# Four-layer graph network: alternating TensorE's three series in the sort, moving scatters, and one compare per edge step

## The edit

A table `numbers` holds the node numbers of every window, so that a one-hot group is one compare of it with the keys; the subtraction of the window's base is gone. In the sort's second phase, TensorE takes one column of `count` for group k+1, one of `at_keys` for group k and one of `turn` for group k+2 in alternation, and ScalarE's copy goes between two snapshots of its group. `edge_messages` no longer adds the scalar part to the message on VectorE: TensorE adds it in PSUM with a second, 64 wide matmul per column. Scatters by target: 90 columns in the first phase of the sort by source, 220 in its second, 130 in `nodes_0`. Scatters by source: 230 in `nodes_0`, 150 in the first `row_sums`, 36 in `n1`, none in the second `row_sums`, where 96 were.

```diff
+            nc.gpsimd.iota(m.numbers[:, :, :], [[P, WX], [1, P]], base=0, channel_multiplier=0, allow_small_or_imprecise_dtypes=True).then_inc(numbered, 1)
...
-                nc.vector.tensor_scalar(rel[b][:, :], key_c[b][:, :], m.base[:, bass.ds(w, 1)], None, ALU.subtract).then_inc(hots.sem, 1)
-                dve.wait_ge(hots.sem, hots.at("rel", k))
                 dve.wait_ge(pe_s.sem, pe_s.at("sum", k - NB))
-                for j in range(J):
-                    ins = nc.vector.tensor_scalar(hot[b][:, j, :], m.iota[:, :], rel[b][:, j:j + 1], None, ALU.is_equal)
-                ins.then_inc(hots.sem, 1)
+                nc.vector.tensor_tensor(hot[b][:, :, :], m.numbers[:, bass.ds(w, 1), :].broadcast_to([P, J, P]),
+                                        key_c[b][:, :].unsqueeze(2).broadcast_to([P, J, P]), ALU.is_equal).then_inc(hots.sem, 1)
...
+                if also:
+                    scatter_pairs(pool, also[0], also[1], m.dma_sem(f"{tag}_a_scattered"))
...
+            @block.gpsimd
+            def _(pool):
+                if also:
+                    scatter_pairs(pool, also[0], also[2], m.dma_sem(f"{tag}_b_scattered"))
...
-                def turn(k, i, b):
-                    pe.wait_ge(copies.sem, copies.at("hot_t", k - 2))
+                def turn(k, b, j):
+                    if j == 0:
+                        pe.wait_ge(copies.sem, copies.at("hot_t", k - 2))
+                    mm = nc.tensor.transpose(turned[b][:, j * P:(j + 1) * P], column_of(hot, k, j), m.ident_b[:, :])
+                    if j == J - 1:
+                        mm.then_inc(turns.sem, 1)
+
+                def count(k, j):
+                    pe.wait_ge(snaps.sem, snaps.at(f"snap{j}", k))
+                    nc.tensor.matmul(run_ps[:, 0:WX], column_of(hot, k, j), column_of(high, k, j), start=False, stop=True,
+                                     skip_group_check=True).then_inc(hists.sem, 1)
+
+                def at_keys(k, b, j):
+                    if j == 0:
+                        pe.wait_ge(copies.sem, copies.at("hot_t", k))
+                        pe.wait_ge(snaps.sem, snaps.at(f"snap{J - 1}", k))
+                        pe.wait_ge(picks.sem, picks.at("picked", k - 2))
+                    mm = nc.tensor.matmul(at[b][:, j * WX:(j + 1) * WX], hot_t[b][:, j, :], run[b][:, j, :], start=True, stop=True)
+                    if j == J - 1:
+                        mm.then_inc(ats.sem, 1)
+
+                def turn_first(k, i, b):
                     for j in range(J):
-                        mm = nc.tensor.transpose(turned[b][:, j * P:(j + 1) * P], column_of(hot, k, j), m.ident_b[:, :])
-                    mm.then_inc(turns.sem, 1)
-
-                def count(k, i, b):
+                        turn(k, b, j)
+
+                def count_first(k, i, b):
                     for j in range(J):
-                        pe.wait_ge(snaps.sem, snaps.at(f"snap{j}", k))
-                        nc.tensor.matmul(run_ps[:, 0:WX], column_of(hot, k, j), column_of(high, k, j), start=False, stop=True,
-                                         skip_group_check=True).then_inc(hists.sem, 1)
-
-                def at_keys(k, i, b):
-                    pe.wait_ge(copies.sem, copies.at("hot_t", k))
-                    pe.wait_ge(snaps.sem, snaps.at(f"snap{J - 1}", k))
-                    pe.wait_ge(picks.sem, picks.at("picked", k - 2))
+                        count(k, j)
+
+                def between(k, i, b):
                     for j in range(J):
-                        mm = nc.tensor.matmul(at[b][:, j * WX:(j + 1) * WX], hot_t[b][:, j, :], run[b][:, j, :], start=True, stop=True)
-                    mm.then_inc(ats.sem, 1)
-                over_fixed(pe, o.groups, (2, turn), (1, count), (0, at_keys))
+                        count(k + 1, j)
+                        at_keys(k, b, j)
+                        turn(k + 2, b, j)
+
+                def last(k, i, b):
+                    for j in range(J):
+                        if k + 1 < o.groups:
+                            count(k + 1, j)
+                        at_keys(k, b, j)
+
+                turn_first(0, 0, 0)
+                turn_first(1, 0, 1)
+                count_first(0, 0, 0)
+                with pe.Fori(0, (o.groups - 2) // 2) as i:
+                    for b in range(2):
+                        between(2 * i + b, i, b)
+                last(o.groups - 2, 0, 0)
+                last(o.groups - 1, 0, 1)
 
             @block.scalar
             def _(act):
...
+                        if j == J // 2:
+                            act.wait_ge(turns.sem, turns.at("turned", k))
+                            nc.scalar.copy(hot_t[b][:, :, :], turned[b][:, 0:J * P].rearrange("p (j e) -> p j e", j=J)).then_inc(copies.sem, 1)
                         act.wait_ge(hists.sem, hists.at("hist0", k) + j)
                         nc.scalar.copy(run[b][:, j, :], run_ps[:, 0:WX]).then_inc(snaps.sem, 1)
-
-                def copy(k, i, b):
-                    act.wait_ge(turns.sem, turns.at("turned", k))
-                    act.wait_ge(ats.sem, ats.at("at", k - 2))
-                    nc.scalar.copy(hot_t[b][:, :, :], turned[b][:, 0:J * P].rearrange("p (j e) -> p j e", j=J)).then_inc(copies.sem, 1)
-                over_fixed(act, o.groups, (1, snap), (2, copy))
+                over_fixed(act, o.groups, (0, snap))
...
-            scatter_pairs(pool, o, range(o.edges // P), scattered)
+            for n, (o, columns) in enumerate(also):
+                scatter_pairs(pool, o, columns, m.dma_sem(f"n0_scattered{n}"))
...
+                    mm = nc.tensor.matmul(sums[b % 2][:, 0:C3], hot[b][:, j, :], scalar_part[b][:, j, :], start=False, stop=True,
+                                          skip_group_check=True)
...
-                link("rel", nc.vector.tensor_scalar(rel[b][:, :], dst_c[b][:, :], m.base[:, bass.ds(w, 1)], None, ALU.subtract))
                 dve.wait_ge(pe_b.sem, pe_b.at("sum", k - NB))
-                for j in range(J):
-                    ins = nc.vector.tensor_scalar(hot[b][:, j, :], m.iota[:, :], rel[b][:, j:j + 1], None, ALU.is_equal)
-                ins.then_inc(dve_f.sem, 1)
+                nc.vector.tensor_tensor(hot[b][:, :, :], m.numbers[:, bass.ds(w, 1), :].broadcast_to([P, J, P]),
+                                        dst_c[b][:, :].unsqueeze(2).broadcast_to([P, J, P]), ALU.is_equal).then_inc(dve_f.sem, 1)
...
-                link("tp3", nc.vector.scalar_tensor_tensor(scalar_part[:, :, :], t[:, :, 3, :], float(3 ** -0.5), dot[b % 2][:, :, :], ALU.mult, ALU.mult))
-                nc.vector.tensor_tensor(message[b][:, :, 0, :], message[b][:, :, 0, :], scalar_part[:, :, :], ALU.add).then_inc(dve_b.sem, 1)
+                nc.vector.scalar_tensor_tensor(scalar_part[b][:, :, :], t[:, :, 3, :], float(3 ** -0.5), dot[b % 2][:, :, :], ALU.mult, ALU.mult).then_inc(dve_b.sem, 1)
...
-        place_edges(nc, m, by_row, "sr")
+        place_edges(nc, m, by_row, "sr", also=(by_dst, range(0, 90), range(90, 310)))
...
-                nodes_0(nc, m, agg, source_1, own_1, att["a1"], 4, 128, by_dst)
+                nodes_0(nc, m, agg, source_1, own_1, att["a1"], 4, 128, ((by_dst, range(310, NGS * J)), (by_row, range(0, 230))))
...
-            row_sums(nc, m, by_dst, "a1v", 4, 128, part_of(512), weight[0], total, also=(by_row, range(0, 176)))
+            row_sums(nc, m, by_dst, "a1v", 4, 128, part_of(512), weight[0], total, also=(by_row, range(230, 380)))
...
-                      w_in=(a["L1_W2l"], a["L1_W2r"]), residual=False, next_att=(att["a2"], 1, 256), also=(by_row, range(176, 320)))
+                      w_in=(a["L1_W2l"], a["L1_W2r"]), residual=False, next_att=(att["a2"], 1, 256), also=(by_row, range(380, NG * J)))
...
-        row_sums(nc, m, by_dst, "a2v", 1, 256, part_of(256), weight[1], total, also=(by_row, range(320, NG * J)))
+        row_sums(nc, m, by_dst, "a2v", 1, 256, part_of(256), weight[1], total)
```

More of the change, by code:

```diff
@@ L141, in _ @@
             nc.gpsimd.memset(m.never[:, :], -BIG).then_inc(numbered, 1)
+            nc.gpsimd.iota(m.numbers[:, :, :], [[P, WX], [1, P]], base=0, channel_multiplier=0, allow_small_or_imprecise_dtypes=True).then_inc(numbered, 1)
         @block.vector
         def _(dve):
-            dve.wait_ge(numbered, 5)
+            dve.wait_ge(numbered, 6)
             nc.vector.tensor_scalar(m.ident[:, :], m.iota[:, :], m.node[:, 0:1], None, ALU.is_equal).then_inc(made, 1)
@@ L317, in edge_sums @@
         attrs = sb("attr", [P, J, A]) if A else None
-        rel, hot, rows = sb("rel", [P, J]), sb("hot", [P, J, P]), sb("rows", [P, J, table.shape[-1]])
+        hot, rows = sb("hot", [P, J, P]), sb("rows", [P, J, table.shape[-1]])
         sums = [ctx.enter_context(nc.psum_tensor(f"{tag}_sums{b}", [P, 512], F32)) for b in range(2)] * 2
@@ L321, in edge_sums @@
         gathered = [m.dma_sem(f"{tag}_gathered{b}") for b in range(NB)]
-        hots = Stages(sem("hots"), ["rel", "hot"])
```

(15 more changed lines are left out.)

## What the kernel has to compute

```python
# L0: sum of messages by target, then an MLP and norms
messages = concat([nodes[senders], edges64], -1) @ W_message
agg = segment_sum(messages, receivers)
# L1: two GATv2 layers (4 heads of 128, 1 head of 256), own node added as an edge, by target
g = (x @ Wl)[src] + (x @ Wr)[dst]
e = einsum('ehc,hc->eh', leaky_relu(g, 0.2), att)
p = exp(e - segment_max(e, dst)[dst])
out = segment_sum((p / segment_sum(p, dst)[dst]) * xl[src], dst)
# L2: attention, 8 heads of 32, softmax and sum by source
# L3: messages from an MLP over 16 radial values and 4 harmonics, by target
r = silu(silu(silu(edge_rbf @ M1) @ M2) @ M3)
tpw = (r @ M4).reshape(-1, 4, C)                       # C = 64
m0e = tpw[:, 0] * x0 * sh0 + tpw[:, 3] * einsum('ecx,ex->ec', x1, sh1) * inv3
m1e = tpw[:, 1] * x0 * sh1 + tpw[:, 2] * x1 * sh0
msg0, msg1 = segment_sum(m0e, rcv), segment_sum(m1e, rcv)
```

## Baseline

| What | Value |
| --- | --- |
| Time, median of 3 | 7821.34 us (7813.11 to 7822.28) |
| The profiled execution | 7818.88 us, span 7817.1 us |
| Busy in the span | PE 5192.0, VectorE 4635.6, GpSimd 3476.8, ScalarE 2404.7 us |
| 160 to 680 us, sort by target, second phase | PE busy 324.54 of 520 us, granted clock 1.00 |
| 840 to 1360 us, sort by source, second phase | PE 307.57 of 520, clock 1.00 |
| 1400 to 2040 us, `edge_sums` | PE 470.04 of 640, GpSimd 484.32, clock 0.81 |
| 2040 to 2640 us, `nodes_0` | PE 330.93 of 600, clock 0.68 |
| 3985 to 4180 us, node stage after the first attention (`n1`) | PE 152.22 of 195, clock 0.76 |
| 6400 to 7400 us, `edge_messages` | PE 771.98 of 1000, VectorE 848.19, clock 0.86 |

### One profiled run, no edit

The page is one execution under the profiler, slowest core; times in us unless marked ns, Lnnn a source line. Parts: engine busy times, 40 slices in busy tenths (PEclk is TensorE's granted clock), DMA queues, the critical chain, the costliest instruction groups (busy, mean ns, idle before and its releaser), DMA issues. The chain is left out here.

```text
span 7817.1 us, 107612 instructions
## 1 busy us (share of the span) xinstructions
PE 5192.0 (66%) x17655; PEld 3279.7 (42%) x17656; DVE 4635.6 (59%) x11095; ACT 2404.7 (31%) x6344; POOL 3476.8 (44%) x3438
## 2 busy tenths in 40 slices
PE   6666665677565477776885664866674667777764
PEld 3454454566433222222354553424442534434443
DVE  5335333333322499998733675628996558888844
ACT  0221221000011288887533664310010123333320
POOL 0000000777777555554677775507771034544410
PEclk9999999878776699998987887978987878898865
DMA  0111111444200266665424897318883212222200
GB/s 25 52 53 30 47 52 62 127 132 132 78 23 23 70 171 171 171 171 155 124 66 83 140 142 113 90 44 239 247 245 88 53 52 64 66 65 64 66 21 17
DMA packets 680074, 749.38 MB, mean 96 GB/s; under 512 B 346927, under 2 KB 498281, under 8 KB 679762
## 3 DMA queue, kind: packets, MB, share of 16 engines
q0 software_dynamic: 180544, 463.47, 24.4%
q1 hardware_dynamic: 499477, 285.38, 14.0%
HBM read 649.08 MB, written 95.24 MB: 95 GB/s over the span
## 5 line engine op out<-in xcount | busy, mean ns | idle before, releaser
L782 POOL DMA_INDIRECT a_rows<-source,a_pair x1476 | 1494.7, 1013 | 805.0 <-PE a_sums L807 339.0
L807 PE MATMUL a_sums<-a_rows,ident 128*128 128x256 f32 (+1 forms) x2832 | 1043.1, 515 | 48.4 <-DVE a_rows L907 45.8
L1650 POOL DMA_INDIRECT e_rows<-table_up,e_idx x532 | 565.6, 1063 | 592.1 <-DMA e_rbf<-in_rbf_t 461.1
L799 PE MATMUL a_near<-own,a_hot_t 128*128 x726 | 336.1, 548 | 738.0 <-DVE a_hot_t L855 737.0
L807 PEld LDWEIGHTS a_sums<-a_rows,ident 128*128 128x128 f32 x2832 | 611.9, 223 | 472.2 <-issue 168.4
L837 ACT ACTIVATE a_rows<-a_rows,a_power 128x128 f32<-128x128 f32 (+1 forms) x2420 | 785.2, 409 | 7.9
L863 DVE TENSOR_TENSOR a_mixed<-a_rows,a_near 128x1024 f32<-128x1024 f32 (+1 forms) x360 | 568.1, 1578 | 192.1 <-DMA a_rows<-source,a_pair 179.9
L351 POOL DMA_INDIRECT e_rows<-in_x,e_idx x532 | 504.6, 948 | 161.9 <-issue 150.7
L799 PEld LDWEIGHTS a_near<-own,a_hot_t 128*128 128x128 f32 x726 | 120.0, 205 | 937.5 <-issue 935.6
L625 POOL DMA_INDIRECT by_dst_slots<-by_dst_pairs,by_dst_place x440 | 446.5, 1015 | 145.4 <-issue 141.8
L365 PE MATMUL e_sums<-e_rows,e_hot 128*128 128x256 f32 x1056 | 355.5, 496 | 218.4 <-DMA e_rows<-in_x,e_idx 184.0
(11 more groups left out here) (509 smaller groups left out, 10430.8 us busy)
## 6 DMA issues: line engine op xcount, KB each, us to landing
a1v_part<-parts SPq DMA_DIRECT2D x125, 256.0 KB, 2.9
parts<-a_part SPq DMA_DIRECT2D x120, 256.0 KB, 2.3
parts<-a_part SPq DMA_DIRECT2D x234, 128.0 KB, 3.8
sd_key_r<-by_dst_key_cols SPq DMA_DIRECT2D x110, 256.0 KB
sr_key_r<-by_row_key_cols SPq DMA_DIRECT2D x104, 256.0 KB, 3.2
a_rows<-source,a_pair POOLq DMA_INDIRECT x1476, 4.7
e_attr<-in_ea SPq DMA_DIRECT2D x133, 128.0 KB
a_near_r<-by_dst_near_f SPq DMA_DIRECT2D x252, 64.0 KB, 5.2
```

What stands on the lines that cost most here:

```text
L782: pool.indirect_dma_start(out=rows[b][:, j, :], out_offset=None, in_=table, in_offset=bass.IndirectOffsetOnAxis(ap=pair[b][:, j, 1:2], axi ...
L799: nc.tensor.matmul(near[b % 2][:, 0:W], hot_t[b % 2][:, 0, :], own[:, bass.ds(w, 1), :].rearrange("p a c -> p (a c)"), start=True, stop=False)
L807: nc.tensor.matmul(sums[b % 2][:, 0:W], m.ident[:, :], rows[b][:, j, V0:V0 + W], start=(j == 0), stop=(j == J - 1)).then_inc(pe_s.sem, 1)
L1650: pool.indirect_dma_start(out=rows[b][:, j, :], out_offset=None, in_=table, in_offset=bass.IndirectOffsetOnAxis(ap=idx[b][:, j:j + 1], axi ...
```

## Measured

New time over old: 0.9406, so faster.

The changed kernel took 7353.97 us (median of four, 7346.16 to 7358.37), the kernel before 7817.68 us (7813.11 to 7822.28): a ratio of 0.9406, 95% interval 0.9389 to 0.9422, or 464 us less. The forecast was 7525 us with a range of 7420 to 7640 us.

A forecast was written before the change was run, and what follows sets the result against it. The prediction took TensorE to set the step in placing and in the last edge stage. Savings of 255 + 8 + 17 + 20 less 4 for the table made 296 us, so 7525 us, range 7420 to 7640.

The forecast's parts named there:

- Waits for the snapshot filled by other columns: Sort's second phase: at-keys and transposition columns cover TensorE's snapshot waits; step 4.95 to about 3.75 us, 255 us less.
- ScalarE's copy: Sort's second phase: the 0.58 us copy, now between two snapshots, runs beside TensorE's work; no separate gain given.
- TensorE's 3.27 us of work per step as a floor: Sort's second phase: TensorE, busy 3.27 us per step, sets the step at 3.3 us plus gaps, about 3.75 us.
- The last edge stage: `edge_messages`: VectorE loses nearly 0.9 us per step, but TensorE's added passes move the bound there; 20 us saved in all.
- The scatters: Moved scatters save 8 us in first node stage, about 17 us after first attention; fit beside sort at 1.27 us each.
- The single compare in the first edge stage: `edge_sums`: saves nothing, since GpSimd issues gathers there without a pause.
- The feared loss of the clock: Sort: busier TensorE falls to half clock, 3.27 us become 6.5, kernel about 8150 us; chance of a slower kernel 0.04.

## Review

### Why the kernel became faster by more than was predicted

**The main cause is the sort's second phase.** With TensorE's alternation and the new place of ScalarE's copy alone, the kernel took 7462.42 us beside 7839.79 us, ratio 0.9515 (0.9499 to 0.9532). Both second phases together fell from 1047.6 to 677.0 us, 371 of the 464 us. The prediction gave them 255 us. The second term that was far off is the last edge stage, 20 us forecast and 108.5 us measured.

**Waits for the snapshot filled by other columns: right, its size in part by luck.** The prediction said that TensorE's matmuls at the keys and its transpositions fit into the waits of the counts, that a step falls from 4.95 to about 3.75 us, and that this is worth 255 us. With TensorE's order alone the kernel took 7570.74 us, 269 us less, and a step (403.1 + 381.1) / 212 = 3.70 us. But the prediction had TensorE set that step, and it did not: it was busy 2.75 us of it and still waited 0.91 us for the first snapshot. A busy time set too high and a wait left out nearly cancelled. With ScalarE's copy moved too, this wait is 43.6 us in the phase by target, 0.40 us per step; before, all waits for snapshots there were 190.2 us in 520.

**ScalarE's copy: wrong, and the largest miss.** The prediction said that the copy, put between two snapshots, runs beside TensorE's work, and gave its move no gain. It does run there; what was overlooked is the place that it left. Before, it stood between the end of `at_keys` (TensorE's reading of the snapshots at the keys) and the next group's first snapshot, on the one path on which snapshots, counts and `at_keys` follow each other. The timeline before shows the copy start at 403.36 us and the snapshot at 403.85, 0.49 us later; 212 times that is 104 us. Moved alone, with TensorE as before, it made the kernel 7738.61 us, ratio 0.9871: 101 us less. On top of the alternation it brought 7570.74 - 7462.42 = 108 us, and a step of (347.9 + 329.1) / 212 = 3.19 us.

**TensorE's 3.27 us of work per step as a floor: wrong.** The sum of busy times by group counts the time twice in which matmuls of two groups overlap: the stretch as a whole, 324.54 us in 105 steps, gives 3.09 us. The rest lies in the order. In the changed kernel TensorE is busy 297.14 us in 347, or 2.73 us per step, with the same matmuls, and there the three groups add up to (259.2 + 122.2 + 89.1) / 108.8 = 4.32 us: in alternation they overlap far more.

**The last edge stage: wrong.** The prediction said that the saved VectorE time is nearly eaten up, because eight short passes of 1.0 to 2 us move the bound to TensorE, and gave 20 us. The stage fell by 108.5 us. With the addition back on VectorE and no added passes it was 43 us longer; with the four compares and the subtraction back, 63 us longer; 43 + 63 = 106. So the bound stayed with VectorE's chain. Its busy time fell from 848.19 / 114 = 7.44 to 787.88 / 120 = 6.57 us per step, and the step from 8.8 to 950 / 120 = 7.9 us: of 132 x 0.87 = 115 us the stage shows 108.5. It isn't VectorE's instructions alone, as VectorE also waits for each step's sums, 0.56 us without the short passes and 0.69 us with them. The size of TensorE's load was off too: its busy time per step rose only from 771.98 / 114 = 6.77 to 835.02 / 120 = 6.96 us, at a granted clock of 0.93 instead of 0.86. Against the kernel without the short passes, 793.51 / 122 = 6.50 us at 0.89, they add 0.46 us, where they take 165.5 / 120 = 1.38 us as a group: they overlap with their neighbours. The traces show the higher clock together with less waiting; which of the two caused the other wasn't tried. The Trainium skill, in Perfetto Trace Analysis, Optimizing Scalar/DVE Operations, says that grouping work into larger operations can improve throughput where the engine is saturated; by that rule, the trace agrees, with four compares of 0.91 us against one of 0.69 us on an engine that is busy 848.19 of 1000 us.

**The scatters: right for the node stages, wrong for the sort.** The prediction gave 8 and 17 us to two node stages; they fell by 17 and 22 us. It said that the scatters fit beside the sort at 1.27 us each. In the second phase they do. In the first phase 25 of them took 2.40 us, each beside a compare of VectorE's that makes one-hots, and the phase grew from 131.1 to 163.2 us; without scatters in it, it took 130.9 us. With all scatters back where they were, the kernel took 7366.94 us, ratio 0.9423 (0.9407 to 0.9439) against 0.9406 (0.9389 to 0.9422): a gain of the move is not shown.

**The single compare in the first edge stage: nearly right.** No gain was forecast, since GpSimd's gathers set that stage. It lost 14 us: gathers took 975 ns instead of 948. With four compares back they took 950 ns, and the stage was 12 us shorter.

**The feared loss of the clock did not come.** The prediction named TensorE at half clock in the sort as the strongest way to a slower kernel. The granted clock there stayed at 1.00.

### What to carry to other kernels

Where engines hand a value round in a ring, write down what starts after each hand-over, on every engine: a copy that is issued ahead of the next link costs its length each round, even on an engine that is 24% busy (ScalarE in the sort, 126.98 of 520 us), and moving it behind the link can give that back. Fill the waits of a serial series with independent work cut to the same grain. Before saying that a bound moves to another engine, compare the added work with the time in which that engine waits for the first one, and take busy time of a whole stretch, not a sum over groups.

### What the runs showed of the hardware that was not expected

- A scatter that GpSimd issues while VectorE makes a long compare of two SBUF operands ends only after it: beside compares of 2.29 us it took 2.40 us and ended about 0.84 us after the compare, otherwise it took 0.96 us. VectorE lost hardly anything (2290 ns on average, against 2283 with no scatters beside). With shorter compares (692 ns) a gather took 975 instead of 948 ns on average. The Trainium skill, SBUF — State Buffer, SBUF: two separate sides, tells of a port pair that VectorE and GpSimd share as an exclusive lock for a whole instruction, held by a VectorE operation with two SBUF inputs against a GpSimd operation that reads SBUF; by that rule, the 2.40 us agree, as the scatter reads its places from SBUF, though no run here shows the lock itself. Beside the short compares of the sort's second phase (349 ns) a scatter took 976 ns.
- TensorE kept the granted clock of 1.00 in the sort, with 324.54 us busy of 520 before and 297.14 of 347 after, while `edge_sums` ran at 0.82 on average with 484.52 of 658 us. No run here shows why.
